# Turning the rows of two expert tiles behind the first layers of the two tiles ahead of them

## The diff under test

In chunk 0 of each call only tiles 0 and 1 are turned and copied ahead of the loop. Tile 2 is turned behind the first layer of tile 0, and tile 3 behind the first layer of tile 1 (ahead of the second layer of tile 0). On ScalarE the copy of tile 2 stands behind the activation of tile 0, and that of tile 3 behind the activation of tile 1. Banks, buffers and the counts of the semaphores stay as they were.

```diff
-            for s in range(GT):
+            for s in range(2):
                 turn_first(s)
             pe.wait_ge(routed, c + 1)
             for s in range(n_tiles + 1):
                 if s < n_tiles:
                     layer1(s)
                     expert[s] = pe.value_load(tile_expert[0:1, s:s + 1], min_val=0, max_val=n_exp - 1)
+                if s < 2:
+                    turn_first(s + 2)
                 if s:
                     layer2(s - 1)
...
-            for s in range(GT):
+            for s in range(2):
                 copy_rows([s], 6 + s % 2)
             for s in range(n_tiles):
...
                 half.then_inc(hid_act, 1)
+                if s < 2:
+                    copy_rows([s + 2], 6 + s % 2)
                 if s % GT == GT - 2 and s // GT + 1 < CHUNKS[c]:
                     copy_rows(chunk(c, s // GT + 1), 6)
```

## What the kernel has to compute

```python
logits = xf @ gate_w.T + gate_b
top1 = jnp.argmax(logits, axis=-1)
for e in range(n_experts):
    h = jax.nn.relu(xf @ w1[e].T + b1[e])      # 128 -> 512
    y = h @ w2[e].T + b2[e]                    # 512 -> 128
    out = out + jnp.where((top1 == e)[:, None], y, jnp.zeros((), y.dtype))

x = x + 0.5 * ffn0(layernorm(x)); x = x + windowed_attention(layernorm(x)); x = x + 0.5 * ffn0(layernorm(x))
x = x + 0.5 * ffn1(x);            x = x + state_space(layernorm(x));        x = x + 0.5 * ffn1(x)
```

## Baseline

| what | before |
|---|---|
| time, median of 3 runs | 1702.85 us (1698.28 to 1703.96) |
| the profiled execution: time / span | 1704.4 us / 1703.1 us |
| TensorE busy | 1235.1 us (73%) |
| VectorE busy | 1175.8 us (69%) |
| ScalarE busy | 945.3 us (56%) |
| GpSimd busy | 570.0 us (33%) |
| turns of the first chunk, L589 | 16, 7.2 us busy, 469 ns each; 89.9 us of idle time of TensorE ahead of them |
| first-layer products, L598 | 672 records, 97.6 us, 293 ns each |
| mean granted clock of TensorE | 0.847 |

### One profiled run, no edit

How to read it: one execution, slowest core, us unless ns; L and a number is a source line. 1 busy time by engine, 2 the same in 40 slices (tenths; PEclk the granted TensorE clock), 3 DMA queues, 4 the chain that set the end, 5 groups by cost and what they waited for, 6 DMA issues and landing times. The chain is left out here.

```text
span 1703.1 us, 36518 instructions
## 1 busy us (share of the span) xinstructions
PE 1235.1 (73%) x13953; PEld 659.7 (39%) x13953; DVE 1175.8 (69%) x2641; ACT 945.3 (56%) x1507; POOL 570.0 (33%) x1034
## 2 busy tenths in 40 slices
PE   2664564447767788999997373877778999998756
PEld 2653454346542222223233273654222222233346
DVE  4348598625778989997873255476898999886234
ACT  1225775112345678878887241134566788888612
POOL 2431177045764321221112434375341111112333
PEclk9976665568579999999999596756999999999958
DMA  8410000022002100000000182000000000000022
GB/s 254 100 49 1 1 4 3 13 69 60 1 1 72 36 2 1 2 1 3 2 2 1 40 213 62 3 0 1 1 1 2 1 2 1 2 2 2 8 56 79
DMA packets 59134, 49.03 MB, mean 29 GB/s; under 512 B 7105, under 2 KB 54194, under 8 KB 58610
## 3 DMA queue, kind: packets, MB, share of 16 engines
q1 hardware_dynamic: 53282, 35.84, 7.9%
q0 software_dynamic: 4736, 9.74, 1.7%
q10 hardware_dynamic: 944, 1.10, 0.2%
HBM read 32.72 MB, written 18.38 MB: 30 GB/s over the span
## 5 line engine op out<-in xcount | busy, mean ns | idle before, releaser
L1808 DVE TENSOR_REDUCE arena<-psum 128x1 f32<-128x512 f32 (+4 forms) x1152 | 680.8, 656 | 138.7 <-PE psum L1619 97.6
L1751 ACT ACTIVATE arena<-psum 128x1024 f32<-128x1024 f32 (+3 forms) x640 | 558.1, 900 | 179.8 <-PE psum L1641 170.7
L1657 PE MATMUL psum<-arena 128*9 128x256 f32 (+2 forms) x4352 | 338.3, 387 | 0.9 <-POOL arena L1868 0.8
L1619 PE MATMUL psum<-arena 64*128 64x128 bf16 (+3 forms) x1664 | 223.1, 316 | 94.7 <-DVE arena L1808 87.0
L1641 PE MATMUL psum<-arena 64*128 64x512 bf16 (+3 forms) x1280 | 227.7, 356 | 23.3 <-ACT arena L1751 16.1
L1868 POOL TENSOR_SCALAR_AFFINE_SELECT arena<-arena 128x256 f32<-128x256 f32 x256 | 103.4, 408 | 367.9 <-ACT arena L1751 364.8
L1619 PEld LDWEIGHTS psum<-arena 64*128 64x128 bf16 x1664 | 69.2, 95 | 270.9 <-DVE arena L1808 233.2
L1641 PEld LDWEIGHTS psum<-arena 64*128 64x128 bf16 x1280 | 62.9, 94 | 175.9 <-ACT arena L1751 78.6
L1657 PEld LDWEIGHTS psum<-arena 128*9 128x9 f32 x4352 | 67.5, 88 | 151.8 <-issue 117.5
L1846 POOL CAST arena<-arena 128x16 bf16<-128x16 f32 x64 | 16.4, 257 | 283.9 <-DVE arena L1813 281.8
L688 DVE TENSOR_SCALAR small<-psum,YT 128x128 f32<-128x128 f32 x168 | 50.6, 343 | 77.7 <-PE psum L598 76.8
(11 more groups left out here) (357 smaller groups left out, 2011.5 us busy)
## 6 DMA issues: line engine op xcount, KB each, us to landing
arena<-taps SPq DMA_DIRECT2D x8, 1024.0 KB
big_w<-in_w SPq DMA_DIRECT2D x2, 2048.0 KB, 19.3
ACCn<-made_rows SPq DMA_DIRECT2D x16, 256.0 KB, 3.8
regions<-sorted_rows SPq DMA_DIRECT2D x5, 741.8 KB, 4.6
sorted_rows<-arena SPq DMA_DIRECT2D x2, 1483.5 KB, 13.9
ACCn<-regions SPq DMA_DIRECT2D x32, 64.5 KB, 1.8
w<-in_w SPq DMA_DIRECT2D x2, 1024.0 KB
ACCn<-sorted_rows SPq DMA_DIRECT2D x6, 258.0 KB, 3.0
```

The source lines that it names most:

```text
L1619: mm = pe.matmul(psum[:, bank_of(("max", (v, m + r))), at:at + w], plain_q[v % 2][rows, a, i * P:(i + 1) * P], keys[rows, 2 * hq + a, key: ...
L1657: mm = pe.matmul(psum[32 * hh:32 * hh + 9, O_BANK, lo:hi], values[:, tile_of(v, j), 4 * hq + hh, :], prob[(t + hh // 2) % N_PROB][:, hh % ...
L1751: act.activation(prob[t % N_PROB][:, :, off:GW], both, ACT.Exp, scale=INV_SQRT_HD).then_inc(a_got, 1)
L1808: dve.tensor_reduce(place, rows, AX.X, ALU.max).then_inc(a_max_got, 1)
```

## Measured

About level: a run takes 0.26% less time than it did.

The changed kernel takes 1698.85 us (median of 20 runs, 1694.97 to 1705.83), the kernel before 1702.74 us in 20 runs beside it. The ratio is 0.9974 with a 95% interval of 0.9963 to 0.9985: 4.4 us faster, between 2.6 and 6.3 us. The gain is 0.26% of the launch; the interval reaches from 0.15% to 0.37%. The page moves hardly at all: span 1700.5 us, TensorE 1239.0 us busy, VectorE 1175.5, ScalarE 943.7, GpSimd 568.7. What the change moved is seen at the starts of the four calls.

What follows compares the result with a forecast made beforehand. Loads bound the fourth call's start (third assumed alike), turns the first call's. Gains of 2.6 us (third and fourth) and 0.4 us (first and second) sum to 3.0 us: 1699.8 us predicted, range 1696.0 to 1703.2.

Steps and rivals of the forecast that it cites:

- The wait that goes: Fourth call, third assumed alike: first layer of tile 0 can start 2.0 us earlier, at about 1644.6 instead of 1646.62.
- The price of the moved turns: Two turns paid between layers: 0.47 us each at most, likelier about 0.3, leaving 1.3 us gained per third or fourth call.
- The first and second call: First layer could start 0.8 us earlier, moved turns take back about 0.6; 0.2 us stays, 0.4 for both calls.
- ScalarE's copies are free: Copies of tiles 2 and 3 lie behind activations of tiles 0 and 1, in ScalarE's waiting time, at no cost.
- Nothing gives the gain back: Later tiles are shifted as a whole, and nothing behind them gives back the 3.0 us gain.
- The strongest way to a slower kernel: TensorE's faster clock four groups of eight later: 11.2 us lost in all, near 1711 us; slower by over 0.3%: 0.05.

## Afterwards

### Why the prediction was right, and which of its terms were mis-sized

A turn is the transpose of one tile's 128 rows on TensorE. A call is one of the four passes through the experts; its length here is the time from the start of its first turn to the start of its last bias add. The kernel before was profiled twice, and the second profile is the one to compare with, for a reason given at the end of this part.

**The wait that goes.** It was argued that in the third and fourth call, where every tile is loaded by itself, the first layer of tile 0 stood idle for the landings of tiles 2 and 3 and could start 2.0 us sooner. That held. The main cause of the measured 4.4 us (2.6 to 6.3) is that in these two calls the first layer of tile 0 no longer stands behind the landings and turns of tiles 2 and 3: it started 3.4 to 3.7 us behind the first turn in three profiles of the old order with its loads as they were, and 1.3 to 1.4 us behind it in the new order, and the two calls became shorter by 1.4 and 2.0 us against the second profile (60.06 to 58.62, 46.48 to 44.46 us). TensorE's granted clock over the first 10 us of these calls was the same (0.66 and 0.66, 0.72 and 0.70), so it is not the clock. Two runs show that it is this wait. With the order left old, but the loads of tiles 2 and 3 issued by a second engine, the first layer started 1.3 and 0.9 us sooner and the two calls were 1.3 and 0.9 us shorter. With the wait made longer instead, by 11.2 us over the four calls, they took 11.8 us more and the span grew by 11.1 us. The share of these two calls, 3.5 us of 4.8, is read from traces: timed by themselves, the new order in the third and fourth call alone gained 1.5 us (3.8 us of gain to 0.7 of loss), and in the first and second alone 2.6 us (5.1 us to none), which ranks neither above the other.

**The price of the moved turns.** It was taken as about 0.3 us each, at most 0.47. This term was too large: the next product starts 0.21 us behind a moved turn. With a first layer 2.2 us sooner and two turns of 0.21 us, the first second-layer product should come 1.8 us sooner, and against the first profile it did (5.1 and 5.2 us behind the first turn, and not 7.0 and 6.9). In the second profile it stood at 6.9 us in the third call and at 6.3 us in the fourth, where the clock had risen 5.7 us behind the first turn, before that product. The forecast was 1.3 us a call, and the calls gained 1.4 and 2.0 us. So the sum of the forecast is short by 0.1 us in one of them and by 0.7 us in the other, and the third call kept less of its earlier start (2.3 us) than the fourth (2.0 us, kept whole); why was not tried.

**The first and second call.** Here 0.2 us a call was forecast. With the new order in those two calls alone they took 50.0 and 49.4 us, against 51.1 and 49.8 us in the second profile and 50.5 and 49.6 us in the kernel where only the other two calls were changed. With a further kernel whose first two calls were in the old order (51.0 and 50.1 us) the gain is 0.5 to 1.1 us in the first call and 0.1 to 0.6 in the second, so the term was too small, mostly in the first. Part of the miss is again the price of a turn: in the changed kernel the first layer starts 0.9 and 1.0 us sooner than in the second profile, and with two turns of 0.21 us the second layer came 0.5 and 0.4 us sooner. What the first call gained beyond that is open. The sum of the forecast was 3.0 us; the calls' lengths give 4.8 us against the second profile (207.4 less 202.6), and the timed gain, between 2.6 and 6.3 us, takes in both. That the time of 1698.85 us lies 1 us from the forecast is in part luck, as the kernel before alone ranged from 1698.2 to 1709.8 us in 20 runs.

**ScalarE's copies are free.** This held where they were put: the copy takes 0.28 us behind the activation of tile 0, and 1.1 us are idle behind it. With TensorE's order new and the copies left ahead of the activations, TensorE waited 1.08 us for the activation in the fourth call, its second layer started 1.1 to 1.3 us later in every call, and the four calls took 7.0 us more than in the changed kernel. Up to 2.4 us of this came behind the start of the second layer in the third and fourth call, where the clock rose later in that profile. The half of the change on ScalarE is no side matter.

**Nothing gives the gain back.** This held inside a call, in sum, by the run with the longer wait. It did not hold to the tenth in each: in the third call the second layer of tile 0 came 1.8 us sooner than in the second profile and the call was 1.4 us shorter. Between the calls the stages do the same work, and there the time differs by up to 6.6 us from one profile to the next, which is more than the gain.

**The clock.** The strongest way to a slower kernel was a faster rate that comes four groups of eight products later. It did not happen: in the changed kernel TensorE has no wait between the first two layers, and behind them (1.9 us for eight records) and a second layer of 1.43 us it is at 1.06 us for eight in the fourth call. The rise was late in the kernels that made TensorE wait: over the 10 us from the first turn the granted clock was 0.50 and 0.51 in the third and fourth call with ScalarE's copies left ahead, and 0.50 in both with the first layer held. It also wanders by chance. The granted clock of the 10 us from 1643 to 1653 us is 0.54 in one profile of the old order, 0.70 in another and 0.73 in the changed kernel: the level rose from 1.2 to 2.4 GHz sooner or later in two executions of one program, and the call with the later rise was 0.4 us longer when its late end is left out (47.72 less 0.88, against 46.48). The Trainium skill, "TensorE: Matmul & The Clock Gate" (What's actually happening), says that "the default state is throttled, and activity releases the throttle"; the trace agrees, as all calls start with products of 1.9 to 2.1 us for eight records after 14 to 29 us in which TensorE was idle.

**What misled.** The two first traces differ by 8.2 us in the four calls. Of this, 2.5 us came from the last tiles, whose bias adds came late in three calls. Profiled a second time, the unchanged kernel had none of it (2.4 us behind the last first layer, and not 3.3), and neither had any other kernel, whether its calls were in the old or the new order.

### What to carry to other kernels

Where a pipeline is filled from loads that land one after another, put ahead of its first step only what that step reads, and let the rest be prepared between the steps; a start made earlier is kept as far as nothing later waits for something else (here 1.4 of 2.3 us in one call and all of 2.0 us in another). Move the work on every engine that takes part, or the engine that keeps the old order holds the others. A gain of a few us in a launch whose other stages wander by more is judged by the length of the stretch that changed, in more than one profile of each kernel, because a single pair of traces here showed 8.2 us where about 5 belonged to the change.

### What was not expected of the hardware

VectorE's load of a register from a tile took longer at the start of the first call than elsewhere. Instructions of VectorE's queue on that line, first in the first call of the kernel before, second profile, and then in the fourth call of the changed kernel (shortest, median and longest in ns, first and last start in us):

```profile
L657 DVEq TENSOR_LOAD <-tile_expert x3: 311/912/1114, 59.8 to 65.0; - x3
```

```profile
L661 DVEq TENSOR_LOAD <-tile_expert x13: 299/305/313, 1650.7 to 1678.2; - x13
```

In the changed kernel the three of the first call took 640 to 892 ns. In the second profile of the kernel before, the 18 that followed in the first call took 300 to 314 ns, and those of the second and third call 299 to 322 ns. Each stands ahead of the copy of a later tile's weights and of the next bias add on VectorE, so that differences of some tenths of a us there can reach the layers that wait for these; this may be part of the first call's gain of up to 1.1 us, where the earlier start explains about 0.5 us. A store of 1,483 KB to memory is issued just before (57.8 us); that it is the reason was not tried. The Trainium skill, "DMA: Bandwidth & Descriptors" (Latency and other measured facts), puts the floor of such a load at about 600 ns. Here 13 of them took 299 to 313 ns, and the measurement decides.
